# Building expert token lists: three passes per compaction step, and the index handed over in two halves

**Profile.** The page is one execution under the profiler, slowest core; times in us unless marked ns, Lnnn a source line. Parts: engine busy times, 40 slices in busy tenths (PEclk is TensorE's granted clock), DMA queues, the critical chain, the costliest instruction groups (busy, mean ns, idle before and its releaser), DMA issues. The chain is left out here.

```text
span 2672.2 us, 26595 instructions
## 1 busy us (share of the span) xinstructions
PE 2273.9 (85%) x6899; PEld 1108.8 (41%) x6899; DVE 2260.4 (85%) x3630; ACT 1603.4 (60%) x3048; POOL 2068.0 (77%) x1108
## 2 busy tenths in 40 slices
PE   5999999999999999999997207862799999999998
PEld 2444444444444444444443103321455555555544
DVE  2999999999999999999999692223699999999985
ACT  4776777777777777777774203532555555555543
POOL 2889889889889889989988006876688887788872
PEclk8999999999999999999999557985899999999999
DMA  2243333333333333333332202331011111111110
GB/s 77 89 119 114 96 118 115 96 118 113 99 118 108 103 113 107 110 106 113 106 99 87 86 0 54 64 48 28 28 32 32 33 37 39 36 32 32 32 31 18
DMA packets 180610, 199.44 MB, mean 75 GB/s; under 512 B 40062, under 2 KB 170988, under 8 KB 180332
## 3 DMA queue, kind: packets, MB, share of 16 engines
q1 hardware_dynamic: 169196, 189.35, 23.1%
q0 software_dynamic: 11264, 8.40, 2.3%
HBM read 164.44 MB, written 33.25 MB: 74 GB/s over the span
## 5 line engine op out<-in xcount | busy, mean ns | idle before, releaser
L915 POOL TENSOR_TENSOR a_hc<-a_h,a_cs 128x896 f32<-128x896 f32 (+1 forms) x448 | 860.3, 1941 | 55.3 <-DVE a_h L778 54.9
L362 PE MATMUL a_y_bank<-a_hc,a_ident 128*128 128x448 f32 (+1 forms) x1792 | 741.4, 544 | 20.4 <-DVE a_yz L798 19.8
L553 ACT ACTIVATE a_da<-a_dt,a_neg_a 128x448 f32<-128x448 f32 (+1 forms) x896 | 551.8, 631 | 295.7 <-DVE a_h L778 290.7
L778 DVE TENSOR_TENSOR_SCAN a_h<-a_da,a_h,a_dbx 128x448 f32<-128x448 f32 x528 | 583.6, 1136 | 9.5 <-ACT a_da L553 4.4
L362 PEld LDWEIGHTS a_y_bank<-a_hc,a_ident 128*128 128x128 f32 x1792 | 331.6, 190 | 325.3 <-issue 273.0
L1777 PE MATMUL c_p_E<-c_w_ex,c_hid 128*128 128x512 f32 x800 | 375.4, 603 | 17.9 <-DVE c_sc L2032 14.4
L2182 POOL TENSOR_TENSOR c_prod<-c_prob,c_qkv 128x1024 f32<-128x1024 f32 x100 | 280.9, 2834 | 118.6 <-DVE c_prob L2056 118.6
L762 DVE TENSOR_TENSOR a_dbx<-a_dtx,a_b_bank 128x896 f32<-128x896 f32 (+1 forms) x308 | 328.4, 1066 | 15.7 <-PE a_b_bank L355 15.5
L903 POOL TENSOR_TENSOR a_dbp<-a_dtx,a_bs 128x896 f32<-128x896 f32 (+1 forms) x140 | 271.6, 1940 | 0.0
L778 DVE TENSOR_TENSOR_SCAN a_h<-a_da,a_h,a_dbp 128x448 f32<-128x448 f32 x240 | 263.7, 1132 | 0.0
L2173 POOL TENSOR_TENSOR c_prod<-c_qkv 128x1024 f32<-128x1024 f32 x100 | 232.0, 2352 | 21.6 <-ACT c_qkv L1845 21.5
(11 more groups left out here) (309 smaller groups left out, 3712.5 us busy)
## 6 DMA issues: line engine op xcount, KB each, us to landing
a_cs<-c_rows SPq DMA_DIRECT2D x96, 896.0 KB, 5.3
a_bs<-c_rows SPq DMA_DIRECT2D x24, 1120.0 KB, 5.6
a_cs<-c_rows SPq DMA_DIRECT2D x16, 900.0 KB, 4.4
c_x<-h_rows SPq DMA_DIRECT2D x100, 64.0 KB, 2.2
heads<-c_ot SPq DMA_DIRECT2D x25, 256.0 KB, 2.0
c_dealt<-heads SPq DMA_DIRECT2D x200, 32.0 KB, 1.9
rolled<-c_res SPq DMA_DIRECT2D x25, 256.0 KB, 2.4
h_rows<-a_th SPq DMA_DIRECT2D x24, 224.0 KB
```

The source lines that it names most:

```text
L362: pe.matmul(y_bank[:, d, 0:g.w], ident[:], hc[:, (g.i * NS + n) % HC_RING, d, 0:g.w], start=(n == 0), stop=(n == NS - 1)).then_inc(s_sum, 1)
L553: act.activation(da[:, k % DA_RING, 0:g.w], dt[g.slot][:, d, 0:g.w], ACT.Exp, scale=neg_a[:, d * NS + n:d * NS + n + 1]).then_inc(s_da, 1)
L778: dve.tensor_tensor_scan(h[:, n, d, 0:g.w], da[:, (g.i * 2 * NS + k) % DA_RING, 0:g.w], x, state, ALU.mult, ALU.add).then_inc(s_scan, 1)
L915: pool.tensor_tensor(hc[:, (q.i * NS + n) % HC_RING, :, 0:q.w], h[:, n, :, 0:q.w], cs[:, n % C_RING, 0:q.w].unsqueeze(1).to_broadcast([P, ...
```

**Timings so far.**

| what | value |
|---|---|
| median of 3 runs | 2667.72 us (2667.56 to 2670.8) |
| the profiled execution | 2674.26 us, span 2672.2 us |
| busy share of the span | PE 85%, DVE 85%, ACT 60%, POOL 77% |
| mean granted clock of TensorE | 0.941 |
| phase B | from about 1485 to 1820 us of the span (first VectorE instruction 1485.51, last scatter issued at 1817.58) |

**Computes.**

```python
logits = x_flat @ Wr                              # 12552 tokens, 8 experts
probs = jax.nn.softmax(logits, axis=0)            # over the tokens
vals, idx = jax.lax.top_k(probs.T, C)             # C = 1024 tokens for each expert
selected = x_flat[idx]
h = jax.nn.gelu(jnp.einsum('ecd,edf->ecf', selected, W1) + b1[:, None, :], approximate=False)
out_e = jnp.einsum('ecf,efd->ecd', h, W2) + b2[:, None, :]
weighted = vals[..., None] * out_e
output = jnp.zeros_like(x_flat).at[idx.reshape(-1)].add(weighted.reshape(-1, Dd))
```

**Change tried.** Each of the first ten compaction steps has three passes instead of four: the bit is spread over the whole word by a shift left and an arithmetic shift right, so `moves` is all ones or zero, and one instruction with two operations on two tensors (invert, then AND) writes what stays. The tile of zeros and its memset are dropped. The ties are kept with one pass that compares and multiplies, after a small pass on one column; the entries' subtraction also multiplies by 2 to the 14th, which replaces a shift pass; the reciprocal is made there instead of after the list. The list's matmuls wait for the list alone and write their two halves to two banks (`p_max`, `p_small`); each half of the index is copied on its own, and GpSimd waits for the first half before the first gather and for the second before the fifth. The table goes through bank `p_tr[0]`.

```diff
-    zeros = sb("zeros", [P, WIDE], I32)
...
+    p_list = p_t
...
-    TABLES, FILLS, ROUNDS = 7, 4, 2 * DIGITS
+    TABLES, FILLS, ROUNDS = 7, 3, 2 * DIGITS
...
-        do(dve.tensor_scalar(rank[:], rank[:], small[:, 9:10], float(CAP), ALU.add, ALU.is_le))
-        do(dve.tensor_tensor(eq[:], eq[:], rank[:], ALU.mult))
+        do(dve.tensor_scalar(small[:, 9:10], small[:, 9:10], -1.0, float(CAP), ALU.mult, ALU.add))
+        do(dve.scalar_tensor_tensor(out=eq[:], in0=rank[:], scalar=small[:, 9:10], in1=eq[:], op0=ALU.is_le, op1=ALU.mult))
...
-        do(dve.tensor_scalar(entry[:], place[:], p_small[:, 131:132], None, ALU.subtract))
-        do(dve.tensor_scalar(entry[:], entry[:], ROW_BITS, None, ALU.logical_shift_left))
+        do(dve.tensor_scalar(entry[:], place[:], p_small[:, 131:132], float(1 << ROW_BITS), ALU.subtract, ALU.mult))
+        do(dve.reciprocal(small[:, 10:11], p_small[:, 132:133]))
...
-            do(dve.tensor_scalar(moves[:, lo:WIDE], cur[:, lo:WIDE], ROW_BITS + b, 1, ALU.logical_shift_right,
-                                 ALU.bitwise_and))
-            do(dve.tensor_copy(new[:, lo:WIDE], cur[:, lo:WIDE]))
-            far = max(lo, step)
-            do(dve.copy_predicated(new[:, far:WIDE], moves[:, far:WIDE], zeros[:, far:WIDE]))
+            do(dve.tensor_scalar(moves[:, lo:WIDE], cur[:, lo:WIDE], 31 - ROW_BITS - b, 31, ALU.logical_shift_left,
+                                 ALU.arith_shift_right))
+            do(dve.scalar_tensor_tensor(out=new[:, lo:WIDE], in0=moves[:, lo:WIDE], scalar=-1, in1=cur[:, lo:WIDE],
+                                        op0=ALU.bitwise_xor, op1=ALU.bitwise_and))
             do(dve.copy_predicated(new[:, lo:WIDE - step], moves[:, lo + step:WIDE], cur[:, lo + step:WIDE]))
...
-        do(dve.reciprocal(small[:, 10:11], p_small[:, 132:133]))
         for j, c in enumerate((1, 10)):
             do(dve.tensor_copy(wide_col[:, j, :], small[:, c:c + 1].to_broadcast([P, P])))
         progs["n_wide"] = count[0]
+        for h in range(2):
+            dve.wait_ge(s_pe, PE_LIST + h)
+            do(dve.tensor_copy(index[:, h * HT:(h + 1) * HT, :],
+                               p_list[h][:, 192:192 + HT * E0].rearrange("p (i e) -> p i e", e=E0)))
+            progs["n_index", h] = count[0]
         dve.wait_ge(s_pe, PE_WIDE)
-        do(dve.tensor_copy(index[:], p_small[:, 192:192 + TILES * E0].rearrange("p (i e) -> p i e", e=E0)))
-        progs["n_index"] = count[0]
-        do(dve.tensor_copy(tab[:], p_small[:, 256:256 + 2 * E0].rearrange("p (j e) -> p j e", j=2)))
+        do(dve.tensor_copy(tab[:], p_tr[0][:, 0:2 * E0].rearrange("p (j e) -> p j e", j=2)))
...
+        pe.wait_ge(s_dve, progs["n_list"])
+        for i in range(TILES):
+            at = 192 + i % HT * E0
+            mm = pe.matmul(p_list[i // HT][:, at:at + E0], listf[:, i * P:(i + 1) * P], member[:], start=True, stop=True)
+            if i % HT == HT - 1:
+                mm.then_inc(s_pe, 1)
         pe.wait_ge(s_dve, progs["n_wide"])
-        for i in range(TILES):
-            pe.matmul(p_small[:, 192 + i * E0:192 + (i + 1) * E0], listf[:, i * P:(i + 1) * P], member[:],
-                      start=True, stop=True)
         for j in range(2):
-            mm = pe.matmul(p_small[:, 256 + j * E0:256 + (j + 1) * E0], wide_col[:, j, :], first[:],
+            mm = pe.matmul(p_tr[0][:, j * E0:(j + 1) * E0], wide_col[:, j, :], first[:],
                            start=True, stop=True)
...
-        pool.memset(zeros[:], 0).then_inc(s_fill, 1)
...
-        pool.wait_ge(s_dve, progs["n_index"])
...
             for i in range(TILES):
+                if e == 0 and i % HT == 0:
+                    pool.wait_ge(s_dve, progs["n_index", i // HT])
```

More of the change, by code:

```diff
@@ L1078, in phase_b @@
         sem, ("tr", "xt", "xw", "lg", "wexp", "share", "hid_mm", "hid", "out", "ot", "turned", "og", "scatter"))
-    TABLES, FILLS, ROUNDS = 7, 4, 2 * DIGITS
+    TABLES, FILLS, ROUNDS = 7, 3, 2 * DIGITS
     PE_TOP, PE_ROW, PE_ABOVE = 2, 4, ROUNDS // 2 + 3
-    PE_EQ, PE_SEL, PE_WIDE = ROUNDS + 5, ROUNDS + 7, ROUNDS + 8
+    PE_EQ, PE_SEL, PE_LIST, PE_WIDE = ROUNDS + 5, ROUNDS + 7, ROUNDS + 8, ROUNDS + 10
     def pe_round(r):
```

**Outcome.** The kernel needs nearly the same time, 0.38% less.

The changed kernel takes 2657.37 us (median of 5 runs, 2654.16 to 2660.8) against 2667.98 us for the kernel before (5 runs, 2667.56 to 2670.8). The ratio is 0.9962 with a 95% interval of 0.9951 to 0.9973: about 10 us faster, between 7 and 13. The forecast was 2657.1 us.

A forecast was written before the change was run, and what follows sets the result against it. A chain of dependent VectorE passes, then the index path to GpSimd's first gather, was taken to set the time; 6.5 + 0.40 + 0.39 + 3.33 = 10.6 us off 2667.72 gave 2657.1 us, range 2651 to 2663.

The forecast's parts named there:

- The chain: VectorE's dependent passes up to the list, then index to first gather: 10.6 us saved, everything behind moves alike; chance 0.70.
- the hole: GpSimd's idle time ahead of the first scatter, waiting for the first expert: 4.27 us, said to stay near 4.3.
- phase C: Stage after the scatters: length unchanged; rival, its work runs at half clock, 16 us of it giving 2673 us; chance 0.04.
- The compaction term: Ten compaction steps: two passes costing 19.5 us replaced by one, 13.0 us over all ten; gain 6.5 us.
- Ties and entries: VectorE passes after the compaction steps: ties gain 0.40 us, entries 0.39 us, the moved reciprocal included.
- Index: From list to first gather: 2.50 us instead of 5.83, gain 3.33 us.
- expert 0 moves differently: Rival: first expert's TensorE work does not simply shift; 2652.8 us if the wait goes, 2662.1 if it grows; chance 0.15.
- Scan's pace: Rival: new compaction pass as slow as the line 1210 scan, losing 3.7 us there; 2667.3 us, no change; chance 0.05.
- table: Rival: first gather waits for the table copy, 5.0 us after the list; 8.1 us won, 2659.6 us; chance 0.04.

The follow-up runs named there:

- steps only: Kernel before with only the new compaction steps and without the tile of zeros; 2655.01 us against 2665.55, ratio 0.9961 (0.9949 to 0.9974).
- pointer: Changed kernel with the ten new passes reading their constant -1 from a tile column; one run, profile span 2653.4 us, list ready 0.6 us later.
- index only: Changed kernel with compaction, ties and entries put back, leaving the index part and moved reciprocal; 2662.18 us against 2665.55, ratio 0.9989 (0.9980 to 0.9998).
- both halves: Changed kernel with the first gather waiting for both halves of the index; one run, profile span 2660.0 us, gather 4.23 us after the list.

**Why the prediction was right, and where not.**

*The chain.* Right. From threshold to first gather the kernel before takes 56.45 + 5.84 = 62.29 us, the changed one 48.38 + 2.52 = 50.90: 11.4 us, and from the first gather on the stage is as long as in the profiles of the kernel before that have no hole. Forecast were 10.6; the medians differ by 10.6 and the ratio by 10. The timed runs cannot tell 10.6 from 11.4, so that the medians meet the forecast to 0.1 us is luck: one term was 0.75 us too small. For the profiled execution the forecast was 2663.7 us and missed by 8: the first profile of the kernel before held the hole and a phase C that was some 4 us longer than in the two later ones.

*The compaction term was mis-sized*: 6.5 us forecast, 7.25 measured (steps only). The new passes took 11.9 us, 12.3 with their gaps, where I had 13.0. Two parts, both in the price row: line 1182 takes its scalar from a column, which costs 0.06 us a pass (pointer), 0.6 in ten; and the new pass grows by (2.04 - 0.98)/(1808 - 786) = 1.04 ns per column, not the 1.135 of the predicated copy, 0.2 us on 2036 columns. So line 1218, with the same operands, was the better row than line 1182, with the same opcode. Even the prediction's bound from it, a price of 12.8 us and a gain of 6.7, did not hold: it scaled the whole pass with the columns, while 0.98 us at 786 columns and 1.04 ns for each further one give 12.3 with gaps. The Trainium skill, "VectorE: DVE Perf Modes", section on the TRN2 errata, gives (N + 151)/0.96 ns for a two-tensor f32 pass; with 786 and 1808 columns that is 0.98 and 2.04 us, both as measured, though these passes are integer and do two operations. The 7.3 us that the prediction worked out by it beside its sum came nearer than the 6.5 in the sum.

*Ties and entries.* Right: list 49.19 with steps only, 48.38 in the whole change, 0.8 us where 0.40 + 0.39 were forecast.

*Index.* Right: gather 2.52 us after the list (2.50 forecast), 3.3 us won; index only gives 2.9 in time, 3.1 forecast for it.

*The hole.* The forecast that the hole ahead of the first scatter stays near 4.3 us missed. I read a row of one execution as the kernel's. It was no term of the sum; had I priced a gain from it, the sum would have been wrong. Whether any of the timed runs that were not profiled had it is not shown: the six other profiles of the two kernels, steps only and index only hold none. The rival built on it (expert 0 moves differently) was possible but did not come from the index matmuls' place: the hole is missing with the old place as well (steps only, and the second and third profiles of the kernel before). A small hole of 0.89 us opened in both halves: from 1614 to 1618, 14.1 to 18.1 us after the first gather, TensorE's granted clock was 0.56 in the mean, against 0.76 and 0.89 over the same stretch in the changed kernel's two profiles, and expert 0's output matmuls began 22.4 us after the first gather instead of 21.7 and 21.1.

*Scan's pace, table, phase C.* The new pass ran at the two-tensor pace; the gather followed the index copy; phase C was 842.0 to 843.5 us in the changed kernel and 842.7 to 847.1 in the kernel before, no loss; the 847.4 of both halves shows that a single execution of a changed version can be as long.

Left open: why expert 0's output came so late in the first profile, its first half after 6.72 us instead of 3.64, while its matmuls' rows span 7.03 us as in the others at a granted clock of 1.00, and what moves the threshold's start between 1543.4 and 1547.6 us from one execution to the next.

**What to carry to other kernels.**

Where one engine's passes run in a chain, price a change start to start, with the nearest row in operands as well as in opcode, and check the price at two widths. Split what the next engine waits for, so that it starts on the first part, and let nothing stand in the chain that it does not need yet. And profile the kernel before twice: marks of the stage under study repeated within 0.03 us here, while a hole of 4 us and several us of the long phases belonged to a single execution.

**What the runs showed of the hardware.**

- A VectorE pass whose scalar is read from a column of a tile took 0.06 us longer than one with the constant in the instruction, at 786 columns (1.04 against 0.98) and at 1808 (2.10 against 2.04).
- The index matmuls, eight columns each, follow TensorE's clock: eight records took 1.88 us at a granted clock of 0.50, and 1.06 us when extra matmuls had brought the clock to 1.00 ahead of them. In the changed kernel's first profile the clock stayed at 0.50 through all sixteen and until 1614 us, in expert 0's first layer. The Trainium skill, "TensorE: Matmul & The Clock Gate", Part 1, has a busy stretch raise the clock; here the extra matmuls did, the index matmuls alone did not.
- In the first profile the sixteen rows of expert 0's output matmuls span 7.03 us as in every other, yet the results reached ScalarE up to 5.3 us later than in the twelve other profiles (12.34 against 7.06 to 7.07): a matmul's row does not show when its result is there; the consumer's row does.
